# Written-out FFN loops and a tile-by-tile last chunk in an attention and FFN kernel

## What was changed

Three things change. The statistics of FFN's second x are taken earlier in attention's last part. All FFN loops are written out, and the last turns leave out the preparation of chunks that don't exist, the last chunk's transposes of x among them. The last chunk's y goes to four PSUM banks, one for each tile (two of them were the banks of the x transposes); its tiles are finished one by one: VectorE reads statistics straight from PSUM, ScalarE normalises tiles 0 and 1, VectorE tiles 2 and 3, VectorE adds the residual, GpSimd makes only the powers, and SyncE stores each tile by itself. TensorE's order over the tiles differs in that chunk.

```diff
--- before.py
+++ after.py
@@ -1298,6 +1298,7 @@
             second_weights_out(old_a)
             second_weights_out(old_b)
             weight_lo(0, 1)
+            first_statistics(1)
             y_statistics(CHUNKS - 2)
             weight_lo(2, 3)
             output_lo(MACROS - 2)
@@ -1318,7 +1319,6 @@
                                     op=ALU.add).then_inc(ffn["sum_chain"], 1)
             dve.wait_ge(ffn["sum_chain"], 2)
             nc.vector.tensor_scalar(ffn["wide"][:, :], ffn["lo_sum"][0:1, 1:2], 0.0, None, ALU.is_gt)
-            first_statistics(1)
 
 
         @block.gpsimd
@@ -1527,6 +1527,10 @@
             sem("down_mm"), sem("y_out"), sem("f_y_chain"), sem("f_y_var_done"), sem("f_y_rstd_done"), sem("f_y_norm"),
             sem("sum_done"))
         y_free = [sem(f"y_free{half}") for half in range(2)]
+        tail_stats, tail_aggr, tail_var, tail_power, tail_bias = (
+            sem("tail_stats"), sem("tail_aggr"), sem("tail_var"), sem("tail_power"), sem("tail_bias"))
+        tail_norm = [sem(f"tail_norm{tile}") for tile in range(TB)]
+        tail_sum = [sem(f"tail_sum{tile}") for tile in range(TB)]
         last_out, last_chain, last_var_done, last_steps, last_x1 = (
             sem("last_out"), sem("last_chain"), sem("last_var_done"), sem("last_steps"), sem("last_x1"))
 
@@ -1539,6 +1543,11 @@
 
 
         HALVES = (range(0, TB // 2), range(TB // 2, TB))
+        LAST = FITERS - 1
+        TAIL = (0, 1, 2, 3)
+
+        def tail_rows(tile):
+            return (ps_t + ps_y)[tile][:, 0:E]
 
         def half_rows(half):
             return y[:, HALVES[half][0]:HALVES[half][-1] + 1, :]
@@ -1548,12 +1557,16 @@
         @block.sync
         def _(sp):
             out_rows = out.rearrange("b (t p) e -> p (b t) e", p=P)
-            with sp.Fori(0, FITERS) as c:
-                for half in range(2):
+            for c in range(FITERS):
+                for half in range(2 if c < LAST else 0):
+                    first = c * TB + HALVES[half][0]
                     sp.wait_ge(sum_done, 2 * c + half + 1)
-                    sp.dma_start(out_rows[:, bass.ds(c * TB + HALVES[half][0], TB // 2), :], half_rows(half)).then_inc(y_free[half], 16)
-            for half in range(2):
-                sp.wait_ge(y_free[half], 16 * (FITERS + 1))
+                    sp.dma_start(out_rows[:, first:first + TB // 2, :], half_rows(half)).then_inc(y_free[half], 16)
+            for n, tile in enumerate(TAIL):
+                sp.wait_ge(tail_sum[tile], 1)
+                sp.dma_start(out_rows[:, LAST * TB + tile, :], y[:, tile, :]).then_inc(y_free[tile // 2], 16)
+            sp.wait_ge(y_free[0], 16 * (FITERS + 2))
+            sp.wait_ge(y_free[1], 16 * (FITERS + 2))
 
         @block.tensor
         def _(pe):
@@ -1579,27 +1592,31 @@
                                 last = nc.tensor.matmul(dst[:, :], wt[n][a][:, at:at + P], xnt[b][:, k, :],
                                                         start=(i + k == 0), stop=(i == len(parts) - 1 and k == KE - 1))
                         last.then_inc(gate_mm if n == "gate" else up_mm, 1)
-                transpose_x(c + 1)
-
-                for tile, slices in ((0, range(KH - 1)), (2, range(KH - 1)), (0, (KH - 1,)), (1, range(KH)), (2, (KH - 1,)),
-                                     (3, range(KH))):
+                if c < LAST:
+                    transpose_x(c + 1)
+
+                    order = ((0, range(KH - 1)), (2, range(KH - 1)), (0, (KH - 1,)), (1, range(KH)), (2, (KH - 1,)), (3, range(KH)))
+                else:
+                    order = ((0, range(KH - 1)), (1, range(KH - 1)), (0, (KH - 1,)), (1, (KH - 1,)), (2, range(KH)), (3, range(KH)))
+                for tile, slices in order:
                     half, to = tile // 2, tile % 2 * E
+                    dst = ps_y[half][:, to:to + E] if c < LAST else tail_rows(tile)
                     for m in slices:
                         if tile == 0:
                             pe.wait_ge(hid_lo, KH * c + m + 1)
                         for i, (a, b) in enumerate(parts):
-                            last = nc.tensor.matmul(ps_y[half][:, to:to + E], hidt[b][:, m, tile * P:(tile + 1) * P],
+                            last = nc.tensor.matmul(dst, hidt[b][:, m, tile * P:(tile + 1) * P],
                                                     wt["down"][a][:, m * E:(m + 1) * E],
                                                     start=(m + i == 0), stop=(m == KH - 1 and i == len(parts) - 1))
-                    if tile % 2:
+                    if (slices[-1] if c == LAST else KH - 1) == KH - 1 and (tile % 2 or c == LAST):
                         last.then_inc(down_mm, 1)
 
             any_wide = pe.value_load(t["wide"][0:1, 0:1], min_val=0, max_val=1)
             with pe.If(any_wide == 0):
-                with pe.Fori(0, FITERS) as c:
+                for c in range(FITERS):
                     chunk(c, NARROW)
             with pe.Else():
-                with pe.Fori(0, FITERS) as c:
+                for c in range(FITERS):
                     chunk(c, WIDE)
 
         @block.scalar
@@ -1614,7 +1631,7 @@
                 nc.scalar.copy(hidt["hi"][:, m, :], hid[:, m % 2, :]).then_inc(hid_hi, 1)
 
             nc.scalar.copy(t["last_y"][:, :, :].rearrange("p t e -> p (t e)"), t["last_bank"][:, :]).then_inc(last_out, 1)
-            with act.Fori(0, FITERS) as c:
+            for c in range(FITERS):
                 for m in range(KH):
                     act.wait_ge(gate_mm, KH * c + m + 1)
                     if m >= 2:
@@ -1623,11 +1640,18 @@
                     if m >= 1:
                         hidden_hi(c, m - 1)
                 hidden_hi(c, KH - 1)
-                x_hi(c + 1)
-                for half in range(2):
+                if c < LAST:
+                    x_hi(c + 1)
+                for half in range(2 if c < LAST else 0):
                     act.wait_ge(y_free[half], 16 * (c + 1))
                     act.wait_ge(down_mm, 2 * c + half + 1)
                     nc.scalar.copy(half_rows(half).rearrange("p t e -> p (t e)"), ps_y[half][:, :]).then_inc(y_out, 1)
+
+            act.wait_ge(tail_bias, 1)
+            act.wait_ge(y_free[0], 16 * FITERS)
+            for tile in range(2):
+                nc.scalar.activation(y[:, tile, :], tail_rows(tile), ACT.Identity, bias=t["y_neg"][:, tile:tile + 1],
+                                     scale=t["y_rstd"][:, tile:tile + 1]).then_inc(tail_norm[tile], 1)
 
         @block.vector
         def _(dve):
@@ -1658,7 +1682,38 @@
             normalise_x(1)
             dve.wait_ge(last_out, 1)
             ffn_statistics(nc.vector, lambda tile: t["last_y"][:, tile, :], t, "last", range(2), last_chain, 0, last_var_done, EPS)
-            with dve.Fori(0, FITERS) as c:
+            def tail_statistics(tile):
+
+                dve.wait_ge(down_mm, 2 * LAST + tile + 1)
+                nc.vector.bn_stats(t["y_stats"][:, tile, :], tail_rows(tile)).then_inc(tail_stats, 1)
+
+            def tail_moments(first, count, step):
+
+                dve.wait_ge(tail_stats, first + count)
+                wait_here()
+                for tile in range(first, first + count):
+                    nc.vector.bn_aggr(t["y_mv"][:, tile, :], t["y_stats"][:, tile, :]).then_inc(tail_aggr, 1)
+                dve.wait_ge(tail_aggr, first + count)
+                nc.vector.tensor_scalar(t["y_var"][:, first:first + count], t["y_mv"][:, first:first + count, 1],
+                                        EPS / WSCALE ** 2, None, ALU.add).then_inc(tail_var, 1)
+
+            def tail_normalise(tile, step):
+
+                dve.wait_ge(tail_power, step)
+                nc.vector.tensor_scalar(y[:, tile, :], tail_rows(tile), t["y_mv"][:, tile, 0:1], t["y_rstd"][:, tile:tile + 1],
+                                        ALU.subtract, ALU.mult).then_inc(tail_norm[tile], 1)
+
+            def tail_residual(tile):
+
+                dve.wait_ge(tail_norm[tile], 1)
+                nc.vector.tensor_tensor(y[:, tile, :], x_res[:, LAST * TB + tile, :], y[:, tile, :],
+                                        ALU.add).then_inc(tail_sum[tile], 1)
+
+            def wait_here():
+
+                nc.vector.memset(t["spare"][:, :], 0.0)
+
+            for c in range(FITERS):
                 for m in range(KH):
 
                     if m >= 2:
@@ -1670,16 +1725,38 @@
                                                    op1=ALU.mult).then_inc(hid_done, 1)
                     if m >= 1:
                         hidden_lo(c, m - 1)
-                    x_statistics(c + 2, m)
+                    if c + 2 < FITERS:
+                        x_statistics(c + 2, m)
                 hidden_lo(c, KH - 1)
-                x_lo(c + 1)
-                normalise_x(c + 2)
-
-                for half in range(2):
+                if c < LAST:
+                    x_lo(c + 1)
+                if c + 2 < FITERS:
+                    normalise_x(c + 2)
+
```

(34 more changed lines are left out.)

## The program it belongs to

```python
# x: (2, 2048, 256); 16 heads of 64; hidden 768; integer FFN weights scaled by 1/127
def attn(x):
    Q, K, V = x @ Wq + bq, x @ Wk + bk, x @ Wv + bv            # per head
    scores = einsum('bhid,bhjd->bhij', Q, K)
    scores = where(abs(i - j) <= 64, scores, 0.0)              # zeros stay in the softmax
    return (softmax(scores) @ V) @ Wo + bo

def ffn(x):
    return (silu(x @ wg.T) * (x @ wu.T)) @ wd.T

x = x + layernorm(attn(layernorm(x)))
x = x + layernorm(ffn(layernorm(x)))
```

## Where the time went without the edit

| | before |
|---|---|
| time, median of 3 (lowest to highest) | 963.1 us (962.64 to 963.22) |
| the profiled execution: time, span | 963.33 us, 961.5 us |
| busy share of the span: PE, PEld, DVE, ACT, POOL | 96%, 84%, 80%, 62%, 44% |
| PE busy, 829 to 847 us | 18.00 of 18.00 us |
| PE busy, 952 to 962 us | 0.00 of 10.00 us |
| PE idle before the FFN's first matmul | 3.48 us |

### One profiled run, no edit

The page is one execution under the profiler, slowest core; times in us unless marked ns, Lnnn a source line. Parts: engine busy times, 40 slices in busy tenths (PEclk is TensorE's granted clock), DMA queues, the critical chain, the costliest instruction groups (busy, mean ns, idle before and its releaser), DMA issues. The chain is left out here.

```text
span 961.5 us, 23750 instructions
## 1 busy us (share of the span) xinstructions
PE 922.0 (96%) x8031; PEld 808.3 (84%) x8031; DVE 764.9 (80%) x2898; ACT 596.2 (62%) x1845; POOL 422.0 (44%) x791
## 2 busy tenths in 40 slices
PE   5899999999999999999999999999999997999995
PEld 3578998989898988889898989898988786888885
DVE  5766878787878788797878787878787886878875
ACT  4255757576667575766666666767575675555553
POOL 3413345353544443535344444444353633345344
PEclk9899999999999999999999999999999999999998
DMA  9100000000000000000000000000000020000001
GB/s 323 47 2 4 3 1 2 2 2 2 2 1 2 2 2 1 2 1 2 2 2 2 2 2 2 1 2 2 2 2 2 17 84 1 23 22 34 31 22 44
DMA packets 12771, 16.90 MB, mean 18 GB/s; under 512 B 556, under 2 KB 11461, under 8 KB 12664
## 3 DMA queue, kind: packets, MB, share of 16 engines
q1 hardware_dynamic: 11960, 13.35, 4.1%
q10 hardware_dynamic: 704, 2.17, 0.6%
HBM read 11.22 MB, written 4.19 MB: 16 GB/s over the span
## 5 line engine op out<-in xcount | busy, mean ns | idle before, releaser
L1339 POOL TENSOR_SCALAR s<-s,neg_em,inv 128x256 f32<-128x256 f32 x512 | 279.9, 561 | 0.1
L926 ACT ACTIVATE s<-s,neg_m 128x256 f32<-128x256 f32 x512 | 254.4, 501 | 0.0
L1121 DVE CUSTOM_DVE_ANT_0 s<-ps_st,masks 128x256 f32<-128x256 f32 x512 | 186.2, 419 | 0.6 <-issue 0.6
L1336 POOL TENSOR_TENSOR r<-em,inv 128x12 f32<-128x12 f32 x128 | 27.4, 214 | 355.3 <-DVE inv L1153 355.3
L663 PE MATMUL ps_st<-ident,s 128*128 128x128 f32 x1024 | 134.7, 275 | 3.6 <-DVE m L1121 2.6
L924 ACT ACTIVATE em<-neg_m 128x4 f32<-128x4 f32 x128 | 26.6, 208 | 175.8 <-DVE neg_m L1126 175.8
L699 PE MATMUL ps_row<-pt,v 128*64 128x128 f32 (+1 forms) x1536 | 125.3, 312 | 0.7 <-DVE ot_lo L1139 0.7
L663 PEld LDWEIGHTS ps_st<-ident,s 128*128 128x128 f32 x1024 | 112.8, 141 | 13.5 <-issue 7.6
L1133 DVE COPY pt<-ps_st 128x512 f32<-128x512 f32 x128 | 87.4, 684 | 35.8 <-PE ps_st L663 33.9
L699 PEld LDWEIGHTS ps_row<-pt,v 128*64 128x64 f32 x1536 | 91.4, 137 | 27.7 <-issue 1.1
L926 ACT ACTIVATION_READ_ACCUMULATOR s<-s,neg_m 128x1 f32 x512 | 98.4, 192 | 0.0
(11 more groups left out here) (244 smaller groups left out, 2383.3 us busy)
## 6 DMA issues: line engine op xcount, KB each, us to landing
x_res<-in_x SPq DMA_DIRECT2D x8, 512.0 KB, 10.3
out<-f_y SPq DMA_DIRECT2D x16, 256.0 KB, 2.1
raw_k<-in_wk ACTq DMA_DIRECT2D x1, 1024.0 KB, 7.9
raw_v<-in_wv SPq DMA_DIRECT2D x1, 1024.0 KB, 10.3
raw_q<-in_wq ACTq DMA_DIRECT2D x1, 1024.0 KB, 11.4
raw_o<-in_wo SPq DMA_DIRECT2D x1, 1024.0 KB, 10.4
f_int_gate<-in_w_gate SPq DMA_DIRECT2D x1, 768.0 KB, 4.8
f_int_up<-in_w_up SPq DMA_DIRECT2D x1, 768.0 KB, 8.1
```

The costliest lines, as they stand in the source:

```text
L926: last = nc.scalar.activation(s[:, slot, u, :], s[:, slot, u, :], ACT.Exp, bias=neg_m[:, slot, u:u + 1], accum_out=total[:, slot, u:u + 1])
L1121: nc.vector.tensor_tensor_reduce(out=s[:, slot, u, :], in0=ps_st[k % 2][h][:, tile * WIN:(tile + 1) * WIN], in1=masks[:, at:at + WIN], sca ...
L1339: last = nc.gpsimd.tensor_scalar(s[:, slot, u, :], s[:, slot, u, :], neg_em[:, slot, u:u + 1], inv[:, slot, u:u + 1], ALU.add, ALU.mult)
```

## A guess before measuring

TensorE, running almost without a gap through the FFN's middle loop bodies, was taken to bound the time. Gains of 1.3 us at the FFN's start and 4.4 us at its end gave 963.1 - 1.3 - 4.4 = 957.4 us, range 955.8 to 959.4.

## Timing with the edit

The edit hardly moved the run time (-0.38%).

| | before | changed |
|---|---|---|
| time, median | 963.1 us (961.59 to 963.89, 5 runs) | 959.47 us (958.36 to 961.05, 5 runs) |
| ratio to before, 95% interval | | 0.9962 (0.9947 to 0.9977) |
| the profiled execution: time, span | 963.33 us, 961.5 us | 961.05 us, 959.3 us |

The change saves 3.6 us (by the interval, 2.2 to 5.1 us). The forecast was 5.7 us; the time lies 0.07 us above the range.

A forecast was written before the change was run, and what follows sets the result against it.

The forecast's parts named there:

- 1.3 us at the FFN's start: Start of the FFN: moved statistics let attention end 1.8 us earlier, 0.5 us of their delay reaches TensorE; net 1.3 us.
- 4.4 us at its end: End of the FFN: dropped transposes and GpSimd's long passes given to other engines make the span end 4.4 us earlier.
- gap ahead of the FFN: Between attention's last matmuls and the FFN: without the wait for GpSimd's power behind VectorE's statistics, 1.8 us less.
- the moved statistics, where they went: Amid the weight transposes: 2.1 us of VectorE statistics delay weight and softmax work, 0.5 us of it reaching TensorE.
- last chunk's transposes dropped: Last chunk: unused x transposes cost TensorE 1.04 us, the uncovered hidt_lo wait about 0.4; some 0.5 us remains as gain.
- from TensorE's last matmul to the end: Kernel's tail: tile 3's last sum 3.4 us behind TensorE, the store 2.8 us behind that; 3.9 us less.
- The way to tile 3's power: Last chunk's tail: ScalarE's first tile and a residual (0.6 + 0.4), bn_stats 0.4, moments 0.4 precede tile 3's power.
- the two normalising and two residual passes of VectorE behind the power: Last chunk's tail: the queue of passes at 0.4 us each, expected to take some 0.9 us beyond tile 3's power.
- The store behind: Kernel's end: the store was expected to stay 2.8 us behind the last sum, 2.1 of it landing.
- leave their work alone: FFN loop bodies in the middle: they bound the time and the change leaves their work unchanged; no gain or loss.
- The strongest way to the other side: Written-out FFN: TensorE waits 1 us for instructions in each of eight chunks, about 965.5 us; slower overall given 0.03.

## Looking back

### Why the prediction was wrong

It said 957.4 us by two gains, 1.3 us at the FFN's start and 4.4 us at its end, with the loops in between unchanged. Measured were 959.47 us against 963.1, a gain of 3.6 us. Term by term, with what the two profiles show (us):

| term | forecast | profiles |
|---|---|---|
| gap ahead of the FFN | -1.8 | -2.1 |
| the moved statistics, where they went | +0.5 | +2.0 |
| first FFN chunk (TensorE's clock) | 0 | -1.6 |
| chunks 2 to 7 | 0 | +1.1 |
| last chunk's transposes dropped | -0.5 | -0.1 |
| from TensorE's last matmul to the end | -3.9 | -4.5 |
| sum | -5.7 | -5.2 |

**The main cause of the measured gain: the last chunk's end, as forecast.** From TensorE's last matmul to the end of the span the kernel took 10.2 us and now takes 5.7 us, since GpSimd's passes over two tiles (powers, normalisation, sums, the last ending 7.3 us behind TensorE) became passes over one tile on VectorE and ScalarE, the last ending 3.5 us behind it. The times agree: with the loops written out in both, and the statistics in their old place in both, the kernel with the new end took 959.22 us and the one with the old end 964.1. Of these 4.9 us, 4.0 lie in the last chunk's end in their profiles, and 0.9 in the first chunk's clock.

That the last sum came 3.5 us behind TensorE, where 3.4 us were forecast, is in part luck. The way to tile 3's power was put at 1.8 us and took 1.4, as ScalarE began its first tile 0.4 us ahead of TensorE's end; the two normalising and two residual passes of VectorE behind the power were put at 0.9 us and took 1.4. The store behind was put at 2.8 us and took 2.2 (2.2 to 2.6 in the four profiles with this end). Dropping the transposes was put at 0.5 us and brought 0.1: they had cost 0.87 us, not the 1.04 us of their row, since the next matmuls start before that row ends, and the wait for hidt_lo in their place cost 0.75 us, not 0.4. The end as a whole came to 4.6 us.

**The step that failed first: the loops in the middle "leave their work alone".** Chunks 2 to 7 took 1.1 us more (108.0 in place of 106.9). In the loop, GpSimd's residual sum started 0.20 us behind its normalisation and so 0.14 us after a hidt_lo pass of VectorE had begun; written out it follows in 0.08 us and starts 0.04 us ahead of that pass. Both read two operands from SBUF. The second to start waits for most of the first: VectorE's pass grew from 0.68 to 1.81 us. Up to the chunk's fifth slice VectorE didn't make that up, and TensorE's down product went from 5.75 to 5.96 us or more in five chunks. With one 0.2 us pass put ahead of GpSimd's sum, VectorE's pass was back at 0.71 us, all these down products at 5.75 us and TensorE's FFN 1.1 us shorter. With the loops alone written out in the kernel before, the 1.81 us pass and the 5.97 us appear too. Why GpSimd's gap is 0.20 us in a loop and 0.08 us written out, no run here shows.

The Trainium skill has a rule for this in "SBUF — State Buffer", section "SBUF: two separate sides": the port pair that VectorE and GpSimd share is an exclusive lock, and a VectorE operation with two SBUF inputs (against a GpSimd one that reads SBUF) or a GpSimd operation, whichever starts first, holds it for the whole instruction. The traces agree that the order decides who pays: GpSimd's 1.30 us became 1.70, VectorE's 0.68 became 1.81. They show slightly less than a full wait. The pass 0.04 us late ended 0.56 us behind the other's end (854.02 and 853.46), 0.12 us less than its own length, and GpSimd's late sum before ended 1.16 us behind VectorE's, 0.14 us less than its own length.

**The term that was mis-sized: the statistics.** The gap ahead of the FFN shrank by 2.1 us, a little more than the 1.8 us forecast. VectorE's 2.1 us of statistics were expected to cost TensorE 0.5 us where they went, an estimate with no row behind it; they cost 2.0 us. TensorE waits 1.23 us for the pass that frees a bank of turned weights, and the statistics of attention's y come so much later that GpSimd's power and its scaling of the last softmax rows are late as well (another wait of 0.48 us on TensorE). With the statistics put back in the changed kernel the time was 959.22 us against 959.47, no change that the times can tell. With them instead in the 2.7 us in which VectorE sat idle, it was 956.21 us; in the profiles 1.8 us of these 3.0 are the shorter gap and 1.6 the first chunk's clock, less what differs elsewhere. The trace before had both facts: the idle 2.72 us ahead of ot_lo, and the order of VectorE's passes around the weight transposes, from which it can be read which pass TensorE takes up next.

**The term that was left out: TensorE's clock.** The first FFN chunk took 1.6 us less in the profile after (17.9 in place of 19.5). Before, the granted clock fell to 0.50 between 808 and 812 us, behind the idle 3.48 us; after, it stayed at 1.00 behind an idle 1.38 us. All seven profiles fall in line: behind gaps of 3.2 to 3.5 us the clock fell and the first chunk took 19.5 to 20.4 us (three profiles), behind gaps of 1.4 to 1.7 us it did not and the chunk took 17.9 us (four). No forecast stood behind this gain; by luck it made up for most of the two losses of 1.1 and 1.5 us.

**What stays open.** By the sections the kernel should have taken 957.9 us (963.1 - 5.2), inside the range. The measured -3.6 us (-5.1 to -2.2) is 1.5 us short of that, and no run says where the 1.5 us are. Single runs of one kernel differ by 2 to 6 us, part of it in the first 20 us: the profile after, the slowest of its five runs, started 3.0 us late. The same holds for the statistics alone. Moved in the kernel before, they make its profile 1.4 us shorter from late attention on, and the ratio of the times is 0.9995 (0.9981 to 1.0009), 1.8 us less to 0.9 us more: that takes in both no gain and the 1.4 us. The strongest way to the other side, TensorE waiting for the fetch of written-out code, did not happen: no such wait stands in its FFN.

### What to carry to other kernels

Work moved off one wait is free only where it lands in idle time of its engine and ahead of nothing that the bounding engine takes up next: the same 2.1 us of statistics brought nothing that the times can tell amid the weight transposes and 3.0 us in a 2.7 us hole some passes later. Where two engines share a way to memory, look at which of a recurring pair starts first; changing the form of a loop shifted it by 0.18 us here, and a pass of 0.2 us can set it right. A tail in which one slow engine finishes the last block is worth cutting in pieces for the engines that have run dry: 10.2 to 5.7 us here.

### What the runs showed of the hardware

The penalty of the pair of VectorE's hidt_lo pass and GpSimd's residual sum does not grow step by step: 0.04 us decide over 1.1 us of VectorE's time per chunk, and it falls wholly on the one that comes second.

TensorE's clock around the FFN's start went with the length of the gap. With 3.2 to 3.5 us of gap (three profiles) it fell: in one still in the gap (0.79 granted from 804 to 806 us, with the first matmul at 806.59), in the others within 1.6 us of the first matmul. The windows view of the kernel before (the last column but two is the granted clock):

```profile
808.00:810.00 2.00, 2.00 (x8) 1.60 (x7) 0.72 (x6) 0.60 (x1) 1.40 (x3) 0.65 0.00 0
810.00:812.00 2.00, 2.00 (x6) 1.55 (x5) 0.71 (x2) 0.60 (x2) 1.85 (x3) 0.50 0.01 4
```

A granted clock of 0.50 is 1.2 of 2.4 GHz. With 1.4 to 1.7 us of gap (four profiles) it stayed at full speed; the changed kernel's first matmuls:

```profile
810.00:812.00 2.00, 2.00 (x9) 1.67 (x10) 1.50 (x9) 1.37 (x2) 0.34 (x1) 1.00 0.01 4
```

That was worth 1.6 us in the first chunk (17.9 in place of 19.5 us), beside the 2.1 us of the gap itself. The Trainium skill ("TensorE: Matmul & The Clock Gate", section "What's actually happening") has the slow clock as the default that activity lifts; the rows agree in the two levels and in the order.

Written out, ScalarE's code holds one table load ahead of the FFN's silu in place of eight at 1.28 us each. TensorE waits for no pass of ScalarE in the FFN before or after; what the loads alone are worth, no run shows.
